# Late messages of a relational attention pass on GpSimd, extras summed in PSUM, and a last pass of 416 gathers

## The chip, the cores and the metric

The kernel runs on one core of a Trainium2 chip. Its time is device microseconds of one execution; three runs of the kernel before gave 4621.99, 4628.44 and 4644.43 us, median 4628.44. One further execution was taken by the hardware profiler. Engine names in the profile: PE is TensorE (PEld its weight loads), DVE VectorE, ACT ScalarE, POOL GpSimd, SP SyncE.

## The reference, cut to what matters

Four message-passing layers over the same graph of 3125 nodes (256 features) and 50000 edges, each behind a layer norm with relu, each added to its input. The change touches the third and the fourth:

```python
# third layer: relational attention, 8 relations, 4 heads of 64
h_stack = jnp.einsum('ni,rdi->rnd', x, W)
h_src = h_stack[edge_type, src].reshape(-1, 4, 64)
h_dst = h_stack[edge_type, dst].reshape(-1, 4, 64)
attn = leaky_relu(sum(h_src * a_src, -1) + sum(h_dst * a_dst, -1), 0.2)
attn = softmax(attn, axis=0)               # over all edges, per head
out = segment_sum((h_src * attn[:, :, None]).reshape(-1, 256), dst, N)

# fourth layer: distance attention, 4 heads
score = a_s[:, src] + a_d[:, dst] + aw_e[:, None] * elem[None, :] + ab[:, None]
w = jnp.exp(-relu(score / 20.0))
pooled = segment_sum(w * feats[:, dst], src, N);  row_sum = segment_sum(w, src, N)
out = pooled / row_sum
```

## The kernel before, in words

The nodes lie in 25 tiles of 128 rows (T = 25). A sort at the start brings the edges into units of 128 edges that share one tile of target nodes. For the relational pass there are NU = 468 units: 393 (NC1) that are gathered, and 75 (KD, three for each tile: R3) extras, which hold leftovers and are copied from a DRAM store that the first 75 units filled. For the last pass there are NC2 units, rounded up to a multiple of the turn U3 = 20: 420.

Each of the five engines runs its own program in order. The generator `walk` writes these programs: step k of a program handles, for every lag l named in it, unit k - l; three dozen units (UR = 36) make a turn of a hardware loop, and the last `static` turns are written out straight. Engines meet by counting semaphores alone (`wait_ge`, `then_inc`; `upto(n)` is the count after unit n).

The relational pass (`relational_attention`, second block; lines 1906 to 2143), for unit n:

- GpSimd (line 1915) gathers 128 rows of 260 numbers into slot n mod 36 of G, once the message of unit n - 36 is made. For extras SyncE does it with a straight copy (line 1941).
- ScalarE makes the one-hot matrix of the edges' rows in the tile in two operations (lines 1014 and 1020, steps n and n + 1). TensorE turns it (line 1954, n + 1), ScalarE copies it out of PSUM (line 2000, n + 2), TensorE multiplies it with the attention terms of the tile's nodes (line 1968, n + 4).
- For every group of twelve units (GR) VectorE runs the softmax chain with a running maximum, on the steps behind the group's last unit: `picked` (2099, 5), `summed` and `masked` (2106 and 2108, 6), `leaky` (2113, 7), `most` (2119, 8), with a transpose on TensorE (1973, 9) `diag` and `total` (2123 and 2126, 10), a spreading matmul on TensorE (1978, 11) and `high`, `fall` and `shifted` (2131 to 2142, 11 and 12); ScalarE takes the exponentials (2014 and 2016, 14).
- VectorE multiplies the gathered rows with the weights: the message (line 2091, step n + 26, ring of 6). TensorE sums the messages into node rows with the one-hot (line 1959, n + 27), VectorE adds the sum to the accumulator of the tile (line 2085, n + 28). Before the first unit of a group the accumulator is rescaled (2077 for gathered units, one tile; 2064 for groups that hold extras only, four tiles at once).

SyncE also loads the records of the last pass into SBUF, in 12 parts, part i behind the message of unit 30 i (line 1930), ahead of the copies of the extras.

The last pass (`distance_attention`; lines 2293 to 2412) works likewise on one relation: gathers into a ring of U3 slots (`gather_rows`, line 1036; a slot is free when its message is made), score in batches of Q3 = 5 units (lines 2399, 2403, 2371, 2375), message (2409, step n + 7), aggregation (2347, n + 9) and add (2391, n + 12).

Of the kernel before, what the change touches and what calls it, by code (L numbers as in the profile page):

```python
# [22 lines left out]
P = 128  # L23
# [16 lines left out]
U3, Q3 = 20, 5  # L40
# [27 lines left out]
EMPTY2 = NC2 // 3  # L68
# [143 lines left out]
def build(nc, x, src, dst, edge_attr_32, edge_attr_64, edge_type_3, edge_type_8, edge_weight,  # L212
# [49 lines left out]
    with top:  # L262
# [1480 lines left out]
        def relational_attention(W3, aw, awe, ab, factor):  # L1743
            WC = D + 2 * NH
            ctx = ExitStack()
            with ctx:
# [110 lines left out]
                with ExitStack() as pctx:  # L1857
# [23 lines left out]
                    ps_a = [ps(pctx, f"ps_a{b}", [P, D]) for b in range(2)]  # L1881
                    ps_m = ps(pctx, "ps_m", [P, 2 * P])

# [4 lines left out]
                    def extras_only(c):  # L1888

                        return isinstance(c[0], int) and c[0] // GR > MIXED  # L1890

# [14 lines left out]
                    with nc.Block() as block:  # L1906
                        @block.gpsimd
                        def _(pool):
                            for n in range(NC1):
                                s = n % UR  # L1910
                                if n >= UR:
                                    pool.wait_ge(sem("msg"), upto(n - UR))
                                    if n - UR < KD:
                                        pool.wait_ge(sem(f"g_out{s}"), n // UR * 16)
                                pool.indirect_dma_start(G[:, s, :], None, rel_d, bass.IndirectOffsetOnAxis(  # L1915
                                    ap=idx[:, 1, n:n + 1], axis=0)).then_inc(sem(f"sw_g{s}"), 16)

                        @block.sync
                        def _(sp):
# [5 lines left out]
                            PART = NC2 // GR  # L1925
                            rows = rec2_d[0:NC2 * P, :].rearrange("(j p) w -> p j w", p=P)
                            with nc.sync.Fori(0, GR) as i:

                                sp.wait_ge(sem("msg"), upto(i * (UR - 6)))
                                sp.dma_start(meta2[:, ds(i * PART, PART), :], rows[:, ds(i * PART, PART), :]).then_inc(sem("meta2_in"), 16)  # L1930
                            for s in range(UR):
                                sp.wait_ge(sem(f"g_out{s}"), -(-(KD - s) // UR) * 16)
                            for k in range(KD):
# [6 lines left out]
                                sp.wait_ge(sem("msg"), upto(n - UR))  # L1940
                                sp.dma_start(G[:, n % UR, :], kept_d[ds(at[k % BACK], P), :]).then_inc(sem(f"x_in{n % UR}"), 16)
                            sp.wait_ge(sem("meta2_in"), GR * 16)

                        @block.tensor
                        def _(pe):
# [3 lines left out]
                            for c1, c4, c9, c11, c27 in walk(nc.tensor, TURNSR, 1, 4, 9, 11, 27, width=UR):  # L1949
                                if c1:  # L1950
                                    n, i, s = c1
                                    pe.wait_ge(sem("hot"), upto(n))
                                    pe.wait_ge(sem("hotT_sb"), upto(n - 2))
                                    t_.transpose(ps_t[s % 2][:], hot[:, s, :], ident[:]).then_inc(sem("hotT"), 1)
                                if c27:
                                    n, i, s = c27
                                    pe.wait_ge(sem("msg"), upto(n))
                                    pe.wait_ge(sem("acc"), upto(n - 2))
                                    t_.matmul(ps_a[s % 2][:], hot[:, s, :], msg[:, s % RING, :],  # L1959
                                              start=True, stop=True).then_inc(sem("agg"), 1)  # L1960
                                if c4:
# [3 lines left out]
                                    if s % GR == 0:  # L1965
# [3 lines left out]
                                              adT[:, ds(b), :].rearrange("p t c -> p (t c)"), start=True, stop=True).then_inc(sem("ad_e"), 1)  # L1969
                                if ends_group(c9):  # L1970
                                    g, q, _ = group(c9)
                                    pe.wait_ge(sem("most"), upto(g))
                                    t_.transpose(ps_m[0:NH, 0:P], most[:, q, :], ident[:]).then_inc(sem("turned"), 1)
                                if ends_group(c11):
                                    g, q, _ = group(c11)
# [6 lines left out]
                        def _(act):  # L1982
                            credit(act, "dist", "hot", "hotT_sb", "ga", "fell", "w")
                            for c0, c1, c2, c5, c14, c28 in walk(nc.scalar, TURNSR, 0, 1, 2, 5, 14, 28, width=UR, static=TURNSR - LASTT):
                                if c28 and at_first_extra(c28):
# [4 lines left out]
                                if c1:  # L1990
# [19 lines left out]
                                if ends_group(c14):  # L2010
                                    g, q, chunks = group(c14)
                                    act.wait_ge(sem("fall"), upto(g))
                                    tiles_in = slice(0, TILES if extras_only(c14) else 1)
# [5 lines left out]
                        def _(dve):  # L2019
# [18 lines left out]
                            bucket = Buckets(nc, mybir.EngineType.DVE, bmap[0:1, 0, :], T - 1, 28, width=UR, part=GR)  # L2038
                            for c5, c6, c7, c8, c10, c11, c12, c26, c28 in walk(nc.vector, TURNSR, 5, 6, 7, 8, 10, 11, 12, 26, 28, width=UR, static=TURNSR - LASTT):
                                if c28:  # L2040
                                    n, i, s = c28
                                    b = bucket(c28)
                                    to = accr[:, ds(b), :]
                                    if at_first_extra(c28):
# [12 lines left out]
                                    if s % GR == 0 and extras_only(c28):  # L2057


                                        g, q = group(c28)[:2]  # L2060
                                        dve.wait_ge(sem("fell"), upto(g))
                                        dve.wait_ge(sem("acc"), upto(n - 1))
# [7 lines left out]
                                    elif s % GR == 0:  # L2070


                                        g, q = group(c28)[:2]
# [9 lines left out]
                                    dve.wait_ge(sem("agg"), upto(n))  # L2083
                                    dve.wait_ge(sem("acc"), upto(n - 1))
                                    v.tensor_tensor(to, ps_a[s % 2][:].unsqueeze(1), to, ALU.add).then_inc(sem("acc"), 1)  # L2085
                                if c26:
                                    n, i, s = c26
                                    dve.wait_ge(sem("agg"), upto(n - RING))
                                    if s % GR == 0:
                                        dve.wait_ge(sem("w"), upto(group(c26)[0]))  # L2090
# [4 lines left out]
                                if ends_group(c5):  # L2095
                                    g, q, chunks = group(c5)
                                    dve.wait_ge(sem("summed"), upto(g - PARTS))
                                    dve.wait_ge(sem("ad_e"), upto(c5[0]))
                                    v.tensor_tensor(picked[:, q, :, :, 0:R8], ps_d[q][:].rearrange("p j (h r) -> p j h r", h=NH),
                                                    of_rel[:, chunks, :].unsqueeze(2).to_broadcast([P, GR, NH, R8]), ALU.mult).then_inc(sem("picked"), 1)  # L2100
                                if ends_group(c6):
                                    g, q, chunks = group(c6)
# [7 lines left out]
                                if ends_group(c7):  # L2110
                                    g, q, chunks = group(c7)
# [3 lines left out]
                                if ends_group(c8):  # L2115
                                    g, q, chunks = group(c8)
# [3 lines left out]
                                if ends_group(c10):  # L2120
                                    g, q, _ = group(c10)
# [5 lines left out]
                                if ends_group(c11):  # L2127
                                    g, q, _ = group(c11)
# [3 lines left out]
                                if ends_group(c12):  # L2132
                                    g, q, chunks = group(c12)
                                    dve.wait_ge(sem("high"), upto(g))
                                    dve.wait_ge(sem("rescaled"), upto(g - PARTS))
                                    if extras_only(c12):
# [371 lines left out]
```

## Time and profile before

| | us |
|---|---|
| profiled execution | 4632.12 |
| its span, first to last instruction | 4630.3 |
| median of three runs (lowest, highest) | 4628.44 (4621.99, 4644.43) |
| relational pass, first gather to last gather | 3354.4 to 3857.0 |
| last pass, first gather to last gather | 4058.4 to 4588.2 |

| engine | busy us | share of the span |
|---|---|---|
| PE | 3773.9 | 82% |
| PEld | 3123.2 | 67% |
| DVE | 3277.1 | 71% |
| ACT | 1878.0 | 41% |
| POOL | 3088.7 | 67% |

Busy shares are means over stages with different limits, so the rows further down are taken from the two passes alone. A PE that is shown busy is not PE at its peak, since the ends of matmuls are modelled. The chain of waits in the page covers only the last few microseconds (the final normalisation on VectorE).

### The profile page before, as it was taken

Reading aid. Unit: us, or ns where it says so; the run is one execution under the profiler, and the core shown is the slowest. Engines: PE = TensorE matmul, PEld = TensorE weight load, DVE = VectorE, ACT = ScalarE, POOL = GpSimd, SP = SyncE. Lnnn points to the kernel's source line nnn. Section 1 sums busy time; section 2 is a strip of 40 time slices with the busy share of each in tenths; the row PEclk is TensorE's granted clock in tenths of the full one; section 3 lists DMA queues with packets and bytes.
Section 4 is the critical chain, followed back from the end, with each engine's and each line's share of the span. In section 5 each row is a group of like instructions: output and inputs, shape, how many; then the busy total and the mean of one; then the engine's idle time right before and its main releaser. Section 6 shows DMA issues by size and latency. Waiting matters only on the chain. (4 is left out here: it accounts for less than half of the span.)

```text
span 4630.3 us, 102500 instructions
## 1 busy us (share of the span) xinstructions
PE 3773.9 (82%) x20832; PEld 3123.2 (67%) x20833; DVE 3277.1 (71%) x9282; ACT 1878.0 (41%) x5451; POOL 3088.7 (67%) x3178
## 2 busy tenths in 40 slices
PE   6699996899879898788998667779877878578886
PEld 3477765788768777687876566667666666366664
DVE  7688885677758788577887667873267778655665
ACT  0477761221124333243334000022266767277774
POOL 0277776777667777677776777767777772077774
PEclk9999998999989999899999778898979899787777
DMA  1244446756527455274551977743474444044444
GB/s 49 86 149 151 149 148 166 177 138 164 138 78 214 124 158 155 59 221 119 157 158 45 313 217 227 242 125 107 133 191 106 106 105 123 24 109 108 109 109 99
DMA packets 643803, 643.12 MB, mean 139 GB/s; under 512 B 314355, under 2 KB 549678, under 8 KB 643534
## 3 DMA queue, kind: packets, MB, share of 16 engines
q0 software_dynamic: 145840, 374.54, 28.8%
q1 hardware_dynamic: 443486, 213.49, 17.4%
q10 hardware_dynamic: 54336, 53.65, 3.3%
q14 instruction: 106, 0.87, 0.1%
q8 instruction: 35, 0.57, 0.1%
HBM read 470.22 MB, written 170.26 MB: 138 GB/s over the span
## 5 line engine op out<-in xcount | busy, mean ns | idle before, releaser
L1036 POOL DMA_INDIRECT G<-h_dram,idx x1572 | 1526.8, 971 | 528.3 <-issue 363.8
L1270 PEld LDWEIGHTS ps_a<-hotm,msg 128*128 128x128 f32 x4716 | 684.2, 193 | 183.6 <-DVE arena L1382 68.0
L1270 PE MATMUL ps_a<-hotm,msg 128*128 128x128 f32 x4716 | 724.5, 281 | 81.4 <-DVE arena L1382 81.0
L1258 PE MATMUL ps_e<-nnw,attT 128*128 128x256 f32 x2358 | 723.8, 390 | 62.1 <-DVE prodm L1375 34.7
L1382 DVE TENSOR_TENSOR arena<-ps_a,arena 128x256 f32 x1404 | 587.2, 418 | 207.6 <-PE ps_a L1270 100.0
L1036 POOL DMA_INDIRECT G<-feat_dram,idx x420 | 403.2, 960 | 328.0 <-POOLq L242 200.4
L712 POOL DMA_INDIRECT rec_dram<-rec,pos x392 | 392.3, 1001 | 316.9 <-ACT rec L591 219.7
L1304 ACT ACTIVATE msg<-prodm 128x256 f32<-128x256 f32 x786 | 327.3, 417 | 636.6 <-DVE prodm L1375 612.0
L726 POOL DMA_INDIRECT rec_dram<-rows,place x392 | 380.2, 970 | 199.8 <-issue 134.1
L1915 POOL DMA_INDIRECT arena<-rel_dram,idx x393 | 384.2, 977 | 126.8 <-issue 82.3
L1258 PEld LDWEIGHTS ps_e<-nnw,attT 128*128 128x128 f32 x2358 | 369.8, 195 | 84.5 <-DVE prodm L1375 42.9
L2347 PE MATMUL ps_a<-msg,hotm 128*128 128x260 f32 x840 | 362.4, 523 | 76.6 <-DVE arena L2391 74.0
L1587 PE MATMUL ps_a<-arena 128*128 128x128 f32 x1572 | 282.3, 335 | 127.4 <-DVE arena L1621 118.2
L624 PE MATMUL ps_g<-W,silu 128*128 128x256 f32 x1568 | 368.7, 380 | 0.8 <-ACT silu L601 0.8
L1014 ACT ACTIVATE dist<-iota,arena 128x128 f32<-128x128 f32 x888 | 356.6, 402 | 30.0 <-ACTq L285 20.5
L1959 PE MATMUL ps_a<-msg,hT 128*128 128x256 f32 x936 | 341.8, 451 | 30.5 <-DVE msg L2091 28.2
L1375 DVE TENSOR_TENSOR prodm<-G,ps_e 128x256 f32<-128x256 f32 x786 | 322.9, 411 | 57.6 <-PE ps_e L1258 25.4
L1587 PEld LDWEIGHTS ps_a<-arena 128*128 128x128 f32 x1572 | 245.2, 235 | 160.8 <-DVE arena L1621 71.1
L624 PEld LDWEIGHTS ps_g<-W,silu 128*128 128x128 f32 x1568 | 289.0, 190 | 45.2 <-ACT silu L601 1.2
L1290 ACT COPY attT<-ps_t 32x128 f32<-32x128 f32 x393 | 99.8, 254 | 424.8 <-PE ps_t L1250 398.1
L2085 DVE TENSOR_TENSOR arena<-ps_a,arena 128x256 f32 x468 | 197.7, 422 | 97.8 <-PE ps_a L1959 85.1
L1621 DVE TENSOR_TENSOR arena<-ps_a,arena 128x256 f32 x468 | 195.6, 418 | 68.1 <-issue 48.3
(365 smaller groups left out, 7490.6 us busy)
## 6 DMA issues: line engine op xcount, KB each, us to landing
gate<-rec_dram SPq DMA_DIRECT2D x126, 384.0 KB
G<-msg_dram SPq DMA_DIRECT2D x300, 128.0 KB
msg_dram<-msg ACTq DMA_DIRECT2D x270, 128.0 KB
rel_dram<-stage SPq DMA_DIRECT2D x25, 1040.0 KB
G<-h_dram,idx POOLq DMA_INDIRECT x1572
aT<-edge_attr SPq DMA_DIRECT2D x98, 128.0 KB
msg_dram<-arena ACTq DMA_DIRECT2D x90, 128.0 KB
attT<-attT_dram SPq DMA_DIRECT2D x74, 144.0 KB
```

The costliest lines, as they stand in the source:

```text
L624: last = t.matmul(ps_g[q][:, j, :], silu[:, b, h, j, q, :], W2[:, h, :], start=False, stop=(h == DH - 1), skip_group_check=True)
L712: pool.indirect_dma_start(rec_d, bass.IndirectOffsetOnAxis(ap=pos[:, b, j:j + 1], axis=0), rec[:, b, j, :], None).then_inc(sem(f"sw_rec{b ...
L726: pool.indirect_dma_start(rec2_d, bass.IndirectOffsetOnAxis(ap=place2[:, n:n + 1], axis=0), rows2[:, n, :], None).then_inc(sem(f"sw_r{n % ...
L1014: nc.scalar.activation(dist[:, s % 2, :], iota[:, 0:P], ACT.Abs, bias=column, scale=-1.0).then_inc(sem("dist"), 1)
L1036: pool.indirect_dma_start(G[:, n % width, :], None, table, bass.IndirectOffsetOnAxis(ap=idx[:, which, n:n + 1], axis=0)).then_inc(sem(f"sw ...
L1258: t.matmul(ps_e[s % BANKS][:], attT[:, s // HU, s % HU, :], nnw[:], start=True, stop=True).then_inc(sem("ew"), 1)
L1270: last = t.matmul(ps_a[s % BANKS][:, h, :], of[:, h * P:(h + 1) * P], hot[:, s, :], start=True, stop=True)
L1382: v.tensor_tensor(to, ps_a[s % BANKS][:].rearrange("p h n -> p (h n)").unsqueeze(1), to, ALU.add).then_inc(sem("acc"), 1)
L1587: last = nc.tensor.matmul(ps_a[s % BANKS1][:, h, :], of[:, h * P:(h + 1) * P], hot[:, s, :], start=True, stop=True)
L1915: pool.indirect_dma_start(G[:, s, :], None, rel_d, bass.IndirectOffsetOnAxis(ap=idx[:, 1, n:n + 1], axis=0)).then_inc(sem(f"sw_g{s}"), 16)
L1959: t_.matmul(ps_a[s % 2][:], hot[:, s, :], msg[:, s % RING, :], start=True, stop=True).then_inc(sem("agg"), 1)
L2347: t_.matmul(ps_a[s % 4][:], hot[:, s, :], msg[:, s % 4, :], start=True, stop=True).then_inc(sem("agg"), 1)
```

## The change

In the relational pass: the messages of the units from OURS = 372 on are made by GpSimd, behind its last gather. Units of groups that hold extras only (from PURE = 396 on) get their one-hots from VectorE, six at a time (HOTS, two tiles of three units); the three matmuls of a tile accumulate in one half of a PSUM bank, two tiles share a bank, and VectorE adds both at once. The softmax steps lie closer together (lags 5, 5, 6, 6, 8, 9, 9 in place of 5, 6, 7, 8, 10, 11, 12, the exponentials at 11 in place of 14), and messages, aggregation and adds lie two steps further back (28, 29, 30). TensorE's last three turns are written out straight, as those of ScalarE and VectorE are already. The records of the last pass come in 13 parts. In the last pass a turn is 16 units in place of 20 and a batch 4 in place of 5, so that 416 units are gathered in place of 420; the sort's fill of the record table goes in four pieces in place of three.

```diff
-U3, Q3 = 20, 5
+U3, Q3 = 16, 4
-EMPTY2 = NC2 // 3
+EMPTY2 = NC2 // 4
+PARTS2 = 13
...
-                    ps_a = [ps(pctx, f"ps_a{b}", [P, D]) for b in range(2)]
+                    ps_a = [ps(pctx, f"ps_a{b}", [P, 2, D]) for b in range(2)]
+                    PURE = (MIXED + 1) * GR
+                    HOTS = 2 * R3
+                    OURS = round_up(NC1 - 29, GR)
...
# GpSimd, behind the gathers
+                            for n in range(OURS, NU):
+                                s = n % UR
+                                pool.wait_ge(sem("agg"), upto(n - RING))
+                                if n % GR == 0:
+                                    pool.wait_ge(sem("w"), upto(n // GR))
+                                nc.gpsimd.tensor_tensor(msg[:, s % RING, :].rearrange("p (h d) -> p h d", h=NH),
+                                                        G[:, s, 0:D].rearrange("p (h d) -> p h d", h=NH),
+                                                        LG[:, n, :].unsqueeze(2).to_broadcast([P, NH, HD]),
+                                                        ALU.mult).then_inc(sem("late_msg"), 1)
...
# SyncE
-                            with nc.sync.Fori(0, GR) as i:
+                            with nc.sync.Fori(0, PARTS2) as i:
...
-                                sp.wait_ge(sem("msg"), upto(n - UR))
+                                if n - UR < OURS:
+                                    sp.wait_ge(sem("msg"), upto(n - UR))
+                                else:
+                                    sp.wait_ge(sem("late_msg"), n - UR - OURS + 1)
...
# TensorE
-                            for c1, c4, c9, c11, c27 in walk(nc.tensor, TURNSR, 1, 4, 9, 11, 27, width=UR):
+                            for c1, c4, c7, c9, c29 in walk(nc.tensor, TURNSR, 1, 4, 7, 9, 29, width=UR, static=TURNSR - LASTT):
...
+                                if c29 and extras_only(c29):
+                                    n, i, s = c29
+                                    pair, at = divmod(n - PURE, HOTS)
+                                    pe.wait_ge(sem("late_msg"), n - OURS + 1)
+                                    if at == 0 and pair < 2:
+                                        pe.wait_ge(sem("acc"), upto(PURE - 1))
+                                    elif at == 0:
+                                        pe.wait_ge(sem("pairs"), pair - 1)
+                                    t_.matmul(ps_a[pair % 2][:, at // R3, :], hot[:, s, :], msg[:, s % RING, :],
+                                              start=(at % R3 == 0), stop=(at % R3 == R3 - 1)).then_inc(sem("agg"), 1)
...
# ScalarE
-                            for c0, c1, c2, c5, c14, c28 in walk(nc.scalar, TURNSR, 0, 1, 2, 5, 14, 28, ...):
+                            for c0, c1, c2, c5, c11, c30 in walk(nc.scalar, TURNSR, 0, 1, 2, 5, 11, 30, ...):
-                                if c0:
+                                if c0 and not extras_only(c0):
                                     one_hot_distance(act, c0, row[:, ds(c0[0])], dist)
...
# VectorE
-                            for c5, c6, c7, c8, c10, c11, c12, c26, c28 in walk(nc.vector, TURNSR, 5, 6, 7, 8, 10, 11, 12, 26, 28, ...):
+                            for c0, picks, sums, leaks, tops, tips, rises, falls, c28, c30 in walk(nc.vector, TURNSR, 0, 5, 5, 6, 6, 8, 9, 9, 28, 30, ...):
+                                if c0 and extras_only(c0) and c0[2] % HOTS == 0:
+                                    n, i, s = c0
+                                    dve.wait_ge(sem("agg"), upto(n + HOTS - 1 - UR))
+                                    one_hots(v, row[:, n:n + HOTS], hot[:, s:s + HOTS, :], iota[:, 0:P])
...
+                                    if extras_only(c30):
+                                        pair, at = divmod(n - PURE, HOTS)
+                                        if at == HOTS - 1:
+                                            dve.wait_ge(sem("agg"), upto(n))
+                                            to = accr[:, AHEAD + 2 * pair:AHEAD + 2 * pair + 2, :]
+                                            v.tensor_tensor(to, ps_a[pair % 2][:], to, ALU.add).then_inc(sem("pairs"), 1)
+                                    else:
+                                        dve.wait_ge(sem("agg"), upto(n))
+                                        dve.wait_ge(sem("acc"), upto(n - 1))
+                                        v.tensor_tensor(to, ps_a[s % 2][:, 0:1, :], to, ALU.add).then_inc(sem("acc"), 1)
-                                if c26:
+                                if c28 and not pool_makes(c28):
```

## Rows read from the trace of the kernel before

**Rows 1.** One line's instructions, both gathers: times, duration in ns, first and last start.

```profile
L1915 POOL DMA_INDIRECT arena<-rel_dram,idx x393: 942/946/2540, 3354.4 to 3857.0; - x197
...
L1036 POOL DMA_INDIRECT G<-feat_dram,idx x420: 940/946/1186, 4058.4 to 4588.2; - x140
```

**Rows 2.** Stretches: length; busy us of PE, PEld, DVE, ACT, POOL; clock, DMA.

```profile
3500.00:3600.00 100.00, 79.71 (x412) 65.88 (x411) 74.53 (x234) 69.56 (x255) 75.93 (x80) 0.90 0.47 107
3858.00:3900.00 42.00, 36.11 (x196) 29.52 (x197) 36.90 (x115) 32.02 (x125) 0.00 (x0) 0.96 0.50 129
3904.90:3918.10 13.20, 11.10 (x63) 9.06 (x63) 12.09 (x37) 10.23 (x39) 0.00 (x0) 1.00 0.44 121
3932.00:3943.00 11.00, 10.49 (x40) 8.98 (x39) 7.04 (x24) 4.24 (x17) 0.00 (x0) 0.53 0.00 0
4200.00:4300.00 100.00, 86.97 (x391) 68.51 (x390) 59.26 (x188) 72.57 (x265) 76.12 (x79) 0.77 0.44 108
```

**Rows 3.** Waits: total us, times, longest; relational pass, last pass, 3858 to 3945.

```profile
POOL arena L1915 <- DVE msg L2091: 37.2, 122, 0.3
...
POOL G L1036 <- DVE msg L2409: 42.3, 139, 0.3
...
PEld ps_d L1968 <- issue: 5.1, 6, 1.0
```

**Rows 4.** Timeline of the relational pass's end: start, us, engine, line, what.

```profile
3862.42 0.28 ACT L2009 COPY picked<-arena 128x48 f32<-128x48 f32 x1 [0.83 <-DMA arena<-rel_dram,idx]
...
3862.96 0.55 DVE L2099 TENSOR_TENSOR picked<-ps_d,of_rel 128x384 f32<-128x384 f32 x1
...
3913.41 0.31 PE L1954 MATMUL ps_t<-ident,hT 128*128 128x128 f32 x1
...
3914.13 0.31 PE L1954 MATMUL ps_t<-ident,hT 128*128 128x128 f32 x1
...
3946.60 0.55 DVE L2099 TENSOR_TENSOR picked<-ps_d,of_rel 128x384 f32<-128x384 f32 x1
...
3968.51 0.42 DVE L2085 TENSOR_TENSOR arena<-ps_a,arena 128x256 f32 x1 [0.24 <-PE ps_a L1959]
```

**Rows 5.** Timeline of the last pass's end, last score and last add.

```profile
4597.72 0.18 DVE L2403 TENSOR_TENSOR score<-score,G 128x20 f32<-128x20 f32 x1 [3.53 <-DMA G<-feat_dram,idx]
...
4604.60 0.43 DVE L2391 TENSOR_TENSOR arena<-ps_a,arena 128x260 f32 x1 [0.39 <-PE ps_a L2347]
```

**Rows 6.** Groups by line, whole span: busy us, mean ns of one, idle before.

```profile
L2091 DVE TENSOR_TENSOR msg<-arena,LG 128x256 f32<-128x256 f32 x468 | 195.1, 417 | 2.7 <-ACT LG L2016 2.7
...
L1025 DVE TENSOR_TENSOR hotm<-iota,meta 128x1152 f32<-128x1152 f32 x52 | 70.4, 1354 | 2.5 <-issue 2.0
```

**Rows 7.** Groups by line on GpSimd, each shape apart.

```profile
L391 POOL IOTA arena<- 128x270 f32 x1 | 0.6, 607 | 0.0
```

**Rows 8.** Groups by line in 3904.9 to 3918.1, one group of twelve units.

```profile
L2091 DVE TENSOR_TENSOR msg<-arena,LG 128x256 f32<-128x256 f32 x13 | 5.4, 414 | 0.0
L2085 DVE TENSOR_TENSOR arena<-ps_a,arena 128x256 f32 x12 | 5.1, 422 | 1.0 <-PE ps_a L1959 0.5 <-issue 0.3
...
L2064 DVE TENSOR_TENSOR arena<-arena,fall 128x1024 f32<-128x1024 f32 x1 | 1.2, 1219 | 0.0
L2106 DVE TENSOR_REDUCE logit<-picked 128x48 f32<-128x432 f32 x1 | 0.6, 594 | 0.0
...
L2067 DVE COPY under<-high 128x16 f32<-128x16 f32 x1 | 0.2, 169 | 0.0
...
L2131 DVE TENSOR_TENSOR high<-high,ps_m 128x4 f32<-128x4 f32 x1 | 0.2, 158 | 0.1
```

**Rows 9.** One line's instructions on SyncE: copies of extras; landing of the record parts.

```profile
L1941 SPq FUSED_REGOPS  x75: 37/37/43, 3842.9 to 3926.3; - x75
...
DMA to landing us min/median/max: 5.0/5.3/9.0
```

More of the change, by code:

```diff
@@ L1890, in extras_only, with pool_makes @@
                         return isinstance(c[0], int) and c[0] // GR > MIXED
+                    def pool_makes(c):
+                        return isinstance(c[0], int) and c[0] >= OURS
                     def tiles_of(g):
@@ L1969, in _ @@
                                               adT[:, ds(b), :].rearrange("p t c -> p (t c)"), start=True, stop=True).then_inc(sem("ad_e"), 1)
+                                if ends_group(c7):
+                                    g, q, _ = group(c7)
+                                    pe.wait_ge(sem("most"), upto(g))
+                                    t_.transpose(ps_m[0:NH, 0:P], most[:, q, :], ident[:]).then_inc(sem("turned"), 1)
                                 if ends_group(c9):
                                     g, q, _ = group(c9)
[L1972 to L1975, printed above, removed]
                                     pe.wait_ge(sem("total"), upto(g))
@@ L2037, in _ @@
                             dve.wait_ge(sem("of_rel"), 1)
[L2038 to L2044, printed above, removed]
+                            bucket = Buckets(nc, mybir.EngineType.DVE, bmap[0:1, 0, :], T - 1, 30, width=UR, part=GR)
+                            for c0, picks, sums, leaks, tops, tips, rises, falls, c28, c30 in walk(nc.vector, TURNSR, 0, 5, 5, 6, 6, 8, 9, 9, 28, 30, width=UR,
+                                                                                    static=TURNSR - LASTT):
+                                if c0 and extras_only(c0) and c0[2] % HOTS == 0:
+                                    n, i, s = c0
+                                    dve.wait_ge(sem("agg"), upto(n + HOTS - 1 - UR))
+                                    one_hots(v, row[:, n:n + HOTS], hot[:, s:s + HOTS, :], iota[:, 0:P])
+                                if c30:
+                                    n, i, s = c30
+                                    if not extras_only(c30):
+                                        b = bucket(c30)
+                                        to = accr[:, ds(b), :]
+                                    if at_first_extra(c30):
                                         dve.wait_ge(sem("under"), upto(MIXED))
@@ L2070, in _ @@
                                     elif s % GR == 0:
-                                        g, q = group(c28)[:2]
+                                        g, q = group(c30)[:2]
                                         dve.wait_ge(sem("fell"), upto(g))
```

77 lines of the change are left out of this document (40 added, 37 removed).

## The prediction

> **What bounds the kernel now.** I read the page first, then the stretches by stage, then who waits for whom in the two passes that the change touches, and last the timeline of the end of the relational pass. The profiled execution took 4632.1 us (span 4630.3); the three runs shown have a median of 4628.4.
>
> In the relational pass the gathers set the pace until they run out. The first starts at 3354.4, the last at 3857.0 [rows 1], 393 of them, so one every 502.6 / 392 = 1.282 us, and no other engine is full in that stretch: DVE is busy 74.5 of 100 us, ACT 69.6 [rows 2]. GpSimd waits 122 times for a message to free a slot, but never over 0.3 us [rows 3]. After 3857 there is no gather left, and the remaining units come from DRAM in straight copies. Now VectorE is the fullest engine: 36.9 of 42 us, and in one group of twelve units 12.1 of 13.2 [rows 2]. The twelve-unit rhythm is seen in the first softmax step, from 3862.96 (units 384 to 395) to 3946.60 (units 456 to 467): six groups in 83.6 us, 13.9 us each; the pass's last add starts at 3968.51 and ends at 3968.9 [rows 4]. TensorE falls to its lower clock once in this stretch (0.53 granted over 11 us) [rows 2].
>
> The last pass is paced by its gathers throughout: 420 from 4058.4 to 4588.2, one every 529.8 / 419 = 1.264 us [rows 1], with GpSimd never held longer than 0.3 us [rows 3].
>
> **The change part by part.**
>
> *Last pass.* Four units fewer (420 to 416) are four gathers of 1.264 us: -5.1 us. What could take it back is the smaller ring: 16 slots instead of 20. A message is issued seven steps behind its unit, so nine units of cover are left where thirteen were, 11.4 us against 16.4 us, for a wait that today never bites. Batches of four instead of five add a fifth more of the small score operations to VectorE and ScalarE, which are busy 59 and 73 of 100 us there [rows 2]: hidden; if that cover were gone it would be 0.2 us a batch at most. The drain (last gather 4588.23, last score 4597.72, last add 4604.60 [rows 5]) keeps its landing and loses one message: about -0.5, bounds -1 to +1. Taken: -5.
>
> *Steady part of the relational pass (units 0 to 371).* Softmax steps move up by up to three units, messages, aggregation and adds move back by two. Nothing is added, so while the gathers pace it the time is 0. What is used up is cover: a gather waits for the message 36 units earlier, which was 26 units behind and is now 28, so ten units of cover (12.8 us) become eight (10.3 us). Taken 0, bounds 0 to +4 (a start two units later, some gathers held).
>
> *Messages 372 to 467 to GpSimd.* VectorE loses 96 messages of 0.417 us. GpSimd gets 96 of unknown price: no two-input operation on it is in this trace. Bounds: below, VectorE's own 0.417 [rows 6]; above, GpSimd's pace for a gather, 1.282 [rows 1]. The nearest row in elements is the index pattern of 128x270 in 0.607 us [rows 7]; I take 0.65, as two inputs are to be read. The wait it adds stands behind the last gather: GpSimd has nothing else queued, TensorE waits for the messages. The first can't start before 3858.0 (last gather's end), perhaps only when that gather has landed, which ScalarE saw at 3862.42 [rows 4]: +3 us taken, 0 to +5.
>
> *Extras (units 396 to 467) in the bank.* Three matmuls now add up in PSUM and VectorE folds two tiles with one add of 512 columns: between 0.422 us (256) and 1.219 us (1024) that is 0.69 us, twice a group, in place of twelve of 0.422 [rows 8]. The one-hots move from ScalarE (two operations a unit) to VectorE, six at a time: 768 columns where 1152 take 1.354 us [rows 6], so 0.90 in proportion; 0.95 taken.
>
> *Sum for one group of twelve.* VectorE: 2 x 0.95 + 2 x 0.69 + rescale 1.22 + 0.17 + ten softmax steps (from 0.594 to 0.158) 2.8 [rows 8] = 7.5 us, from 12.1. ScalarE loses most of its 10.2 us [rows 2]. GpSimd: 12 x 0.65 = 7.8. TensorE, which is unchanged: the closest two transposes stand 0.72 us apart [rows 4], 12 x 0.72 = 8.6, and a reload of bucket numbers of 0.85 a group (5.1 us in six [rows 3]) and about 0.5 for the two small softmax matmuls: 10.0. So TensorE becomes the bound. It runs its program in order and still waits for the softmax steps and the one-hots of VectorE twice a group; for these I add 1.5 us (bounds 0 and 3.2, where 3.2 leaves no gain beside the group of 13.2 in [rows 2]). Six groups: 6 x 11.5 = 69, and 1.5 for one stretch at the lower clock: 70.5 instead of 83.6, -13.
>
> *Drain.* From the last first-step (3946.60) to 3968.9 are 22.3 us, because VectorE has 24 messages and adds left. With GpSimd the 24 messages are 15.6 us, and a matmul and an add of 0.7 each and a little waiting make 17.3: -5.
>
> *SyncE.* The records of the last pass are loaded in 13 parts, the last behind message 360 instead of 330, and ahead of the copies of the extras, which began at 3842.9 [rows 9]. That message is there about 3 us after that (unit 360 for 357); a part lands in a median of 5.3 us [rows 9]. The first copies are needed at 3862: hidden, by over 8 us; without that cover 5 us. Four fills of the record table instead of three at the very start: hidden, 0 to 0.5. TensorE's last three turns become straight code: 0, bounds -1 to +2.
>
> *Total.* -5 (last pass) + 3 - 13 - 5 (relational) = -20 us. From the profiled execution that is 4612, from the median 4608. **Forecast 4610 us**, with 4602 to 4618 for this case alone.
>
> **A rule that speaks against it.** GpSimd's gathers show no price of running beside VectorE: VectorE's message, which reads two operands from SBUF, takes 0.414 us without gathers [rows 8] and 0.417 over the whole pass [rows 6]. The Trainium skill (SBUF — State Buffer, "Who interferes with whom") says that a VectorE instruction with two SBUF inputs and a GpSimd instruction that reads SBUF exclude each other for the whole instruction, while one that only writes is not held. By that rule the gathers tell nothing about the new messages, and no run here shows it yet; it is the first rival.
>
> **Rivals.**
>
> 1. *GpSimd's messages and VectorE's SBUF-only operations take turns.* Per group VectorE has 2 x 0.95 (one-hots) + 1.22 + 0.17 (rescale) and four small ones of about 0.19: 4.1 us. With 7.8 us of messages that is 11.9 us serial, and each of eight operations can find a message of 0.65 under way, half of it on average: 2.6 us more for VectorE, part of it seen by TensorE: 13 us. The groups gain about 0.9 us each (-5), the drain 3, the start loses 3: -5, and -5 from the last pass: 4618 from the median, 4610 to 4632. For it: both engines are busy two thirds of the time. Against: nothing in the trace.
> 2. *GpSimd becomes the pace, slower than before.* At t us a message the pass ends at 3858 + 3 + 96 t + 1.5. It passes the old 3968.9 and the 5 us of the last pass at t = 1.16. At the upper bound, 1.282, it ends at 3985.6: +17 - 5 = +12, 4640; with rival 1's turns on top (0.35 a unit) up to 4674. For it: GpSimd needs 1.28 for each gather [rows 1]. Against: the row of 0.607 for 270 elements.
> 3. *TensorE's waits vanish with VectorE's load.* Groups at 10.0 to 10.3 us with no low-clock stretch: another 8 us less, 4600, 4592 to 4604. For it: VectorE has 4 us free in each group. Against: the steps of the softmax chain stay in order on three engines.
> 4. *The last pass doesn't shorten*, because 16 slots hold gathers back: each turn of 16 that costs 0.2 us or more takes the 5 us back, 4613 to 4620. Against: 9 units of cover.
>
> **Chances.** Forecast 0.48; rival 1 0.27; rival 2 0.08; rival 3 0.13; rival 4 0.04. About 0.5% (23 us) is what a measurement of this kernel can tell from no change, so faster means under 4605.3: a third of the forecast's case (0.15) and all but a little of rival 3 (0.12), with a little of rival 1: 0.30. Slower means over 4651.6: a third of rival 2, 0.04. The rest is within: 0.66. The range, with the later half of rival 1 and the earlier part of rival 3 in it: 4597 to 4636.
>
> **What the profile after would show.** Right: the message line on GpSimd with starts 0.7 to 1.0 apart after 3858; group rhythm of the first softmax step near 11.5 us; VectorE's busy share in the tail near two thirds; TensorE waiting little for messages; relational end about 3954; 416 gathers in 526 us. Wrong: message starts over 1.1 us apart, or VectorE's rescale and one-hots stretched beyond 1.22 and 0.95 (rival 1); gathers of the last pass waiting over 0.3 us for messages (rival 4); a rhythm still at 13 us with GpSimd idle between messages (the softmax chain sets it, not an engine's load).

## The result and the profile after

The changed kernel took 4680.67 us (median of 5 runs, 4673.51 to 4682.70), the kernel before 4628.44 beside it: ratio 1.0107, 95% interval 1.0086 to 1.0128. It is slower, by some 50 us, where 4610 was forecast, and the time lies above the range. The profiled execution of the changed kernel took 4682.7 us (span 4680.9), so the two profiled executions differ by 50.6 us, about as much as the medians (52.2), and can be compared stretch by stretch.

The gathers of the two passes in the changed kernel (columns as in [rows 1]; the indented line is idle time of GpSimd before relational gathers until VectorE's message, us and times):

```profile
L1923 POOL DMA_INDIRECT arena<-rel_dram,idx x393: 941/947/2529, 3355.0 to 3895.5; - x197
...
  DVE msg L2143: 80.4, 128
...
L1037 POOL DMA_INDIRECT G<-feat_dram,idx x416: 942/949/1212, 4112.3 to 4639.9; - x139
```

The relational gathers now take 540.5 us instead of 502.7 [rows 1]: 38 us are lost where the forecast had nothing. Stretches of the changed kernel, one of the steady part and the six groups of the tail (columns as in [rows 2]):

```profile
3500.00:3600.00 100.00, 75.59 (x372) 60.70 (x373) 70.90 (x214) 63.87 (x231) 67.98 (x72) 0.88 0.39 95
3913.60:3999.80 86.20, 70.76 (x376) 60.65 (x375) 51.47 (x119) 21.36 (x88) 47.26 (x73) 0.85 0.35 96
```

In the same 100 us GpSimd issues 72 gathers instead of 80, and every engine is less busy than in [rows 2]: nobody has more work, so something holds them all. Waits of the changed kernel from the first to the last relational gather (total us, times, longest):

```profile
PEld ps_a L1997 <- DVE msg L2143: 114.0, 110, 2.6
...
DVE arena L2137 <- issue: 81.4, 30, 3.6
POOL arena L1923 <- issue: 80.5, 264, 0.3
POOL arena L1923 <- DVE msg L2143: 80.4, 128, 1.6
```

GpSimd's waits for a message come to 1.6 us each at the longest, where [rows 3] had 0.3. TensorE waits 114 us for messages, and VectorE stands idle 30 times before an add without a reason that the view can name ("issue"), 81 us in all. One such gap on VectorE's timeline (start, length, engine, line, what, idle time before):

```profile
3638.97 0.42 DVE L2137 TENSOR_TENSOR arena<-ps_a,arena 128x256 f32 x1 [0.23 <-PE ps_a L1997]
3639.31 0.41 DVE L2143 TENSOR_TENSOR msg<-arena,LG 128x256 f32<-128x256 f32 x1
3642.25 0.42 DVE L2137 TENSOR_TENSOR arena<-ps_a,arena 128x256 f32 x1 [2.53 <-issue]
```

Register instructions are not counted as busy, so the gap must be looked for by its line, the reload of twelve bucket numbers in `Buckets`. First the kernel before, then the changed one, 3400 to 3960 (PEldq is TensorE's own reload, DVEq VectorE's):

```profile
L188 PEldq TENSOR_LOAD <-bmap x37: 337/851/1122, 3399.6 to 3940.2; - x37
L188 DVEq TENSOR_LOAD <-bmap x37: 845/849/1145, 3414.3 to 3954.1; - x37
```

```profile
L189 PEldq TENSOR_LOAD <-bmap x34: 845/849/1020, 3400.0 to 3954.5; - x34
L189 DVEq TENSOR_LOAD <-bmap x33: 2721/2729/3501, 3399.2 to 3936.6; - x33
```

VectorE's load of the same twelve numbers went from 0.85 to 2.73 us; TensorE's, whose distance was not changed, stayed at 0.85. The difference in the code is where the load starts: `(s + lag) % 12 == 0` gives starts at numbers 8, 20, 32 with VectorE's add at distance 28 (a multiple of four numbers, 16 bytes) and at 6, 18, 30 with distance 30 (8 bytes beside it). Counted with its reloads, VectorE is taken up for 87 of the 100 us shown above (70.9 and six loads of 2.73), where it was 80 before (74.5 and seven loads of 0.85). Whether this sum or the single stop of 2.7 us sets the slower pace, no run tells apart.

The whole profiled difference by stretches, from the gather and add rows of each trace (us; "aligned" is the first experiment, "best" the ninth):

| stretch | before | after | aligned | best |
|---|---|---|---|---|
| up to the first relational gather | 3354.4 | 3355.0 | 3360.6 | 3349.8 |
| first to last relational gather | 502.7 | 540.5 | 501.3 | 502.7 |
| to the first softmax step of units 384 to 395 | 5.9 | 18.1 | 5.1 | 5.8 |
| six groups | 83.6 | 86.2 | 83.5 | 76.7 |
| to the end of the last add | 22.3 | 16.6 | 16.6 | 15.3 |
| to the first gather of the last pass | 89.4 | 95.8 | 95.7 | 88.4 |
| first to last gather of the last pass | 529.9 | 527.7 | 526.2 | 525.6 |
| to the end of the span | 42.1 | 41.0 | 41.1 | 40.7 |

Of the edits only the four fills of the record table in place of three, and experiment 1's copy of the bucket table, lie in the first line; the kernels of experiments 4 to 10, alike up to there, spread from 3349.8 to 3358.6 us in it, so it tells nothing of the change.

### The profile page after: what moved, and what is told of

It is laid out like the page before. It is cut to its first block and busy times, and to the rows that moved or that the text cites. A ratio compares the mean times of both kernels' runs of the same rounds, so it can differ in the third digit from the quotient of the medians.

```text
span 4680.9 us, 102196 instructions
## 1 busy us (share of the span) xinstructions
PE 3778.5 (81%) x20812; PEld 3120.2 (67%) x20813; DVE 3252.8 (69%) x9170; ACT 1847.8 (39%) x5335; POOL 3150.9 (67%) x3270
## 5 line engine op out<-in xcount | busy, mean ns | idle before, releaser
L1037 POOL DMA_INDIRECT G<-h_dram,idx x1572 | 1527.8, 972 | 526.2 <-issue 361.6
L1383 DVE TENSOR_TENSOR arena<-ps_a,arena 128x256 f32 x1404 | 587.1, 418 | 205.9 <-PE ps_a L1271 95.3
L1997 PE MATMUL ps_a<-msg,hT 128*128 128x256 f32 x792 | 298.6, 464 | 119.7 <-DVE msg L2143 111.6
L1015 ACT ACTIVATE dist<-iota,arena 128x128 f32<-128x128 f32 x812 | 326.0, 402 | 25.0 <-ACTq L286 21.3
L2137 DVE TENSOR_TENSOR arena<-ps_a,arena 128x256 f32 x396 | 167.2, 422 | 142.3 <-issue 86.2
L2006 PEld LDWEIGHTS ps_d<-adT,hotT 128*128 128x128 f32 x936 | 207.2, 228 | 64.9 <-issue 30.6
```

Of the source, the lines that this page charges most:

```text
L1015: nc.scalar.activation(dist[:, s % 2, :], iota[:, 0:P], ACT.Abs, bias=column, scale=-1.0).then_inc(sem("dist"), 1)
L1037: pool.indirect_dma_start(G[:, n % width, :], None, table, bass.IndirectOffsetOnAxis(ap=idx[:, which, n:n + 1], axis=0)).then_inc(sem(f"sw ...
L1383: v.tensor_tensor(to, ps_a[s % BANKS][:].rearrange("p h n -> p (h n)").unsqueeze(1), to, ALU.add).then_inc(sem("acc"), 1)
```

## Experiments

Each ratio is to runs of the kernel before taken beside the experiment: 4637.82 us for experiments 1 to 4, 4638.05 for 5 to 8, 4630.73 for 9 to 11.

Theory A: the start of VectorE's bucket load costs it all. Theory B: messages two units later leave the gathers too little cover, whatever a load costs.

**1. The change with VectorE's table shifted by two numbers**, so that its loads start at multiples of four again:

```diff
+ shifted_map = sb(ctx, "shifted_map", [1, NU + 4], I32)
+ vmap = shifted_map[0:1, 2:2 + NU]
+ step(v.tensor_copy(vmap, bmap[0:1, 0, :]))
- bucket = Buckets(nc, mybir.EngineType.DVE, bmap[0:1, 0, :], T - 1, 30, width=UR, part=GR)
+ bucket = Buckets(nc, mybir.EngineType.DVE, vmap, T - 1, 30, width=UR, part=GR)
```

> The changed kernel, with one edit: VectorE reads its bucket numbers in the relational pass from a copy of the table that starts two words later. Its loads of twelve numbers then start at words 8, 20, 32 (a multiple of 16 bytes) and no longer at 6, 18, 30. Theory A (the load of a start off the 16-byte grid takes 2.73 us in the trace after, where it took 0.85 before, and this makes VectorE the pace of the steady part): loads back at 0.85 us, one gather every 1.28 us in place of 1.38, last gather near 3857 in place of 3895, total 4622 to 4636. Theory B (messages two units later leave gathers too little cover, whatever the loads take): loads may get shorter, but gathers still wait up to 1.6 us for messages, last gather near 3890, total 4672 to 4682.

Measured: 4633.18 us against 4637.82 for before, ratio 0.9991 (0.9982 to 1.0001). The loads, and VectorE's idle time before its adds, first to last gather:

```profile
L189 DVEq TENSOR_LOAD <-shifted_map x30: 846/851/1321, 3406.7 to 3847.5; - x30
```

```profile
DVE arena L2140 <- issue: 8.8, 14, 0.7
```

A's 50 us are there; with messages still at distance 28 the gathers take 501.3 us. What the change was to bring is not.

**2. The kernel before with the same shift**, its loads now at 10, 22, 34; nothing else is edited:

```diff
- bucket = Buckets(nc, mybir.EngineType.DVE, bmap[0:1, 0, :], T - 1, 28, width=UR, part=GR)
+ bucket = Buckets(nc, mybir.EngineType.DVE, vmap, T - 1, 28, width=UR, part=GR)
```

> The kernel before, with one edit: VectorE reads its bucket numbers in the relational pass from a copy of the table that starts two words later, so its loads of twelve start at words 10, 22, 34 (8 bytes off the 16-byte grid) instead of 8, 20, 32. Theory A: each of 39 loads takes 2.7 us in place of 0.85; the steady part slows to 1.34 to 1.40 us a gather, and the end gets 1.9 us slower per group: total 4655 to 4690. Theory B: no change, 4622 to 4634.

Measured: 4681.72 us, ratio 1.0094 (1.0075 to 1.0112), 44 us more.

```profile
L188 DVEq TENSOR_LOAD <-shifted_map x28: 2721/2732/3446, 3397.6 to 3842.4; - x28
```

Two numbers' shift of a table makes the kernel before as slow as the changed one. B is out: the later messages alone cost nothing (experiment 1), and the shift costs 44 us without them.

The two agree in the total, not in the place. From the first relational gather to the first softmax step of units 384 to 395 it takes 543.2 us here, 34.6 more than before, with gathers 1.33 us apart (1.34 to 1.40 expected); the changed kernel takes 558.6 there, 52.2 more than the aligned one. The rest of the loss lies in the tail here (six groups 95.4 us for 83.6, last step to last add 26.6 for 22.3), where the kernel before goes on reloading for every group and the changed one does not. So the same loads cost more in the changed kernel; whether its later messages, its closer softmax steps or something else makes them dearer was not tried.

**3. The last pass alone**: the kernel before with `U3, Q3 = 16, 4`, `EMPTY2 = NC2 // 4` and 13 record parts.

> The kernel before with the last pass's part of the change alone: turns of 16 units, batches of 4, 416 gathers, records in 13 parts. Forecast: 4 gathers of 1.264 us fewer, 4623 (4620 to 4626). Rival (16 slots hold gathers back): gathers of the last pass wait over 0.3 us for messages, 4628 to 4640.

Measured: 4629.72 us, ratio 0.9982 (0.9972 to 0.9992), some 8 us less (4 to 13), where 5 were forecast. So the aligned change gained at most what its last pass gives alone; the relational tail gave nothing.

**4. The change with the distances 26, 27, 28 of before** for message, aggregation and add:

```diff
- for c1, c4, c7, c9, c29 in walk(nc.tensor, TURNSR, 1, 4, 7, 9, 29, width=UR, static=TURNSR - LASTT):
+ for c1, c4, c7, c9, c29 in walk(nc.tensor, TURNSR, 1, 4, 7, 9, 27, width=UR, static=TURNSR - LASTT):
```

In the same way VectorE's 28 and 30 become 26 and 28, its `Buckets` 28, and ScalarE's 30 becomes 28.

> The changed kernel with messages, aggregation and adds at lags 26, 27, 28 again (the softmax steps stay drawn together, late messages stay on GpSimd). VectorE's loads start at words 8, 20, 32 again. Theory A and theory B both: steady part back at 1.28 us a gather, total 4620 to 4636. If it equals the aligned variant within 4 us, the two units are worth nothing by themselves; if it is still near 4680, neither theory holds and the softmax steps drawn together are the cause.

Measured: 4631.54 us, ratio 0.9985 (0.9975 to 0.9994); the loads take 0.85 us again. It is within 2 us of the aligned variant, so by its own expectation the two units are worth nothing by themselves. It is the base of the next four, which ask where the tail's gain went. The timeline of one tail group, from the aligned change:

```profile
3920.19 0.31 PE L1980 MATMUL ps_t<-ident,hT 128*128 128x128 f32 x1
...
3920.90 0.31 PE L1980 MATMUL ps_t<-ident,hT 128*128 128x128 f32 x1
...
3924.59 0.24 DVE L2174 TENSOR_REDUCE most<-logit 128x4 f32<-128x48 f32 x1
3924.75 0.95 DVE L1026 TENSOR_TENSOR hT<-iota,arena 128x768 f32<-128x768 f32 x1
...
3924.89 0.27 PE L2014 MATMUL ps_m<-ident,most 128*4 128x128 f32 x1 [0.95 <-DVE most L2174]
...
3925.75 0.33 PE L1980 MATMUL ps_t<-ident,hT 128*128 128x128 f32 x1 [0.59 <-DVE hT L1026]
...
3930.20 0.45 PE L1980 MATMUL ps_t<-ident,hT 128*128 128x128 f32 x1
...
3931.59 0.45 PE L1980 MATMUL ps_t<-ident,hT 128*128 128x128 f32 x1
```

TensorE's transposes stand 0.71 us apart, then it waits for VectorE's `most` (0.95) and one-hots (0.59), and a little later its units stand 1.39 us apart: the lower of its two clocks (1.2 for 2.4 GHz). Over the six groups the granted clock is 0.92 before, 0.86 in the aligned change, and its waits there are:

```profile
PEld ps_a L2000 <- POOL msg L1933: 4.6, 4, 1.2
PEld ps_t L1980 <- DVE hT L1026: 3.6, 7, 0.8
PEld ps_m L2014 <- DVE most L2174: 3.2, 3, 1.1
...
PEld ps_m L2019 <- DVE total L2181: 1.4, 2, 0.7
```

That view's eight lines sum to 17.6 us: 12.8 for other engines and 4.8 of "issue", read here as its own bucket reloads. As an estimate the group time closes with them (the waits are those of weight loads, which can overlap a matmul that still runs): TensorE's own work is 6 x (12 x 0.72 + 0.5) = 54.8, as in the prediction; the waits 17.6; and a mean clock of 0.86 means 28% of 83.5 us at half speed, 23.4 us in which 11.7 are lost. Together 84.1, measured 83.5.

Theory T: TensorE's waits and clock set the tail. Theory U: GpSimd's messages set it.

**5. The base with the one-hots of extras two units earlier**:

```diff
- if c0 and extras_only(c0) and c0[2] % HOTS == 0:
-     n, i, s = c0
+ if c0 and isinstance(c0[0], int) and PURE <= c0[0] + 2 < NU and (c0[0] + 2) % HOTS == 0:
+     n, s = c0[0] + 2, (c0[2] + 2) % UR
```

> The kernel with the messages two units earlier again (its tail groups take 14 us although no engine is full) with one edit: VectorE draws the six one-hots of the extras two units earlier, ahead of the first softmax step instead of behind it. Theory T (in the tail TensorE sets the pace; it waits for VectorE's one-hots and softmax steps, and runs at its lower clock after such waits): the waits of the transposes for the one-hots (4.5 us over the four last groups) go, low-clock time with them; groups near 13 us, 4 to 8 us less, about 4625. Theory U (GpSimd's messages, taking turns with VectorE, set the pace): groups stay near 14 us and the time within 2 us of 4631.

Measured: 4631.73 us against 4638.05, ratio 0.9986 (0.9977 to 0.9996): no change to the base. TensorE's waits in its six groups:

```profile
PEld ps_m L2011 <- DVE most L2171: 10.3, 4, 2.8
PEld ps_a L1997 <- POOL msg L1930: 5.7, 5, 1.3
```

The wait for the one-hots is gone (3.5 us in the base), and the wait for `most`, now queued behind them on VectorE, has taken its place (10.3 us, 5.5 in the base). T's number failed.

**6. The base with the softmax distances of before**: VectorE 5, 6, 7, 8, 10, 11, 12, TensorE 9 and 11, ScalarE 14.

> The same base with the softmax steps at the distances that they have in the kernel before (5, 6, 7, 8, 10, 11, 12 on VectorE, 9 and 11 on TensorE, 14 on ScalarE), so each step on one engine stands a unit or more behind the one it needs on another. Theory T: TensorE's waits for the two small softmax matmuls (8.9 us over the four last groups) go; groups near 12.5 us, 6 to 10 us less, about 4623. Theory U: no change, within 2 us of 4631.

Measured: 4629.48 us, ratio 0.9982 (0.9973 to 0.9991). Alone it can't be told from the base, and T's number failed here too: the waits for the two small matmuls are gone, those for the one-hots went from 3.5 to 12.5 us.

**7. Both edits.**

> Both edits together: one-hots two units ahead and softmax distances of the kernel before. Theory T: TensorE is left with its own work, 10 to 11 us for a group, and hardly falls to the lower clock; 12 to 18 us less than the base, about 4615. Theory U: within 3 us of 4631.

Measured: 4626.51 us, ratio 0.9973 (0.9963 to 0.9982). That is some 5 us less than the base, a third of what T gave, and the intervals overlap. In the profiled executions the six groups take 79.1 us for 81.0 in the base, both at a clock of 0.89. Together the waits of TensorE's weight loads in the six groups come to 16.7 us in the base and to 19.4, 17.1 and 15.3 in experiments 5 to 7: the edits moved the waits and did not take them away. So these runs neither show T nor rule it out: that TensorE's waits and clock set the tail stays a reading of the rows.

**8. The base with the late messages on VectorE.**

> The same base with the 96 late messages on VectorE again instead of GpSimd; everything else stays (extras added in the bank, one-hots of extras on VectorE, softmax steps drawn together). Theory T: VectorE has 7.5 + 12 x 0.42 = 12.5 us for a group, still under 14, so TensorE's waits grow a little: 0 to +8 us, 4631 to 4639. Theory U: the stretched small operations (0.2 to 0.6 us each) and GpSimd's turns go, 3 to 8 us less.

Measured: 4640.57 us, ratio 1.0006 (0.9997 to 1.0015), about 10 us slower than the base. U is out: GpSimd's messages help, by 10 us; six groups take 91.0 us without them and 81.0 with them. But this run showed something else: from the last add to the first gather of the last pass it takes 88.9 us, as before (89.4), where the changed kernel and experiments 1 and 4 to 7 take 93.6 to 96.3. VectorE's timeline at the end of the block, before and after:

```profile
3968.51 0.42 DVE L2085 TENSOR_TENSOR arena<-ps_a,arena 128x256 f32 x1 [0.24 <-PE ps_a L1959]
3976.31 0.17 DVE L2156 COPY most<-high 128x4 f32<-128x4 f32 x1 [7.37 <-PEq L242]
```

```profile
4015.73 0.69 DVE L2133 TENSOR_TENSOR arena<-ps_a,arena 128x512 f32<-128x512 f32 x1 [2.67 <-PE ps_a L1988]
4029.13 0.17 DVE L2208 COPY most<-high 128x4 f32<-128x4 f32 x1 [12.71 <-PEq L243]
```

GpSimd's instructions that end the block, in the changed kernel (a drain is the instruction by which an engine closes a block):

```profile
L1914 POOLq EVENT_SEMAPHORE  x2: 17/17/17, 4021.7 to 4021.8; - x2
...
L1914 POOLq DRAIN  x1: 9326/9326/9326, 4012.3 to 4012.3; - x1
```

GpSimd's drain ends at 4021.6. Its last message starts at 4014.3 and ends at 4014.9: the drain ends 6.7 us later, and so it does in all of experiments 1 and 4 to 7. VectorE's last add was done at 4016.4. Before, GpSimd's drain ended at 3865.4, under the tail.

Theory D: this drain is what the block's end waits for. Rival E: the longer end has another cause.

**9. Experiment 7 with the last twelve messages on VectorE** (`on_pool(n)` is `n < NU - GR`; each engine's late messages have a semaphore of their own).

> The best version so far (messages two units earlier, one-hots two units ahead, softmax distances of before) with the last twelve messages (units 456 to 467) on VectorE instead of GpSimd. Theory D: at the end of the pass all engines wait for GpSimd's drain, which ends 6.7 us after its last message in every run with messages on GpSimd; with its last message some 9 us before the end the drain lies beside VectorE's messages, and from the last add to the next block's first VectorE instruction it takes 7.4 us as before instead of 12.7: 5 us less, ratio about 0.996. Rival E: the longer block change comes from something else (more straight code, for one) and stays at 12.7; the time stays within 2 us of the base, 0.9973.

Measured: 4613.47 us against 4630.73, ratio 0.9966 (0.9952 to 0.9979). It beats both kernels: it is 17 us under the runs of before beside it. VectorE's timeline at the block's end:

```profile
3949.63 0.69 DVE L2142 TENSOR_TENSOR arena<-ps_a,arena 128x512 f32<-128x512 f32 x1 [1.18 <-PE ps_a L1997]
3957.93 0.17 DVE L2217 COPY most<-high 128x4 f32<-128x4 f32 x1 [7.61 <-PEq L243]
```

7.6 us for 12.7: D holds. The profile gives it 5 us; the ratios of experiments 7 and 9, each to its own runs of before, give 3, with intervals that overlap.

**10. The same with messages 432 to 459 shared in turn**, the last eight on VectorE (`n < NU - 3 * GR or n < NU - 8 and n % 2 == 0`).

> The same with messages 432 to 459 made in turn by GpSimd (even) and VectorE (odd), and the last eight on VectorE. Theory D: as for the run with the last twelve, and since the drain of 15 us goes at GpSimd's 0.65 a message where two engines would need half, up to 4 us less again: ratio 0.995 to 0.996. Rival: the two engines read SBUF in turns, or TensorE's 0.72 a unit sets it, and sharing gives nothing over the last twelve alone.

Measured: 4617.32 us, ratio 0.9970 (0.9957 to 0.9982). Sharing gives nothing over experiment 9; last step to last add takes 16.8 us, not less than 15.3. TensorE's weight loads wait 6.9 us for VectorE's messages in this stretch, 3.5 in experiment 9, so sharing put VectorE in GpSimd's place; what sets the stretch stays open.

**11. The kernel before with only the last message on GpSimd.**

> The kernel before with one message of 468, the last, made by GpSimd. Theory D: its drain then ends 6.7 us after that message, some 5 us after VectorE's last add: 5 us slower than before, ratio 1.001, with 12 to 13 us from the last add to the next block's first VectorE instruction where before has 7.4. Rival E: 7.4 us as before and no change in the time.

Measured: 4635.91 us, ratio 1.0010 (1.0001 to 1.0019).

```profile
3968.77 0.42 DVE L2092 TENSOR_TENSOR arena<-ps_a,arena 128x256 f32 x1 [0.21 <-DVE arena L2092]
3978.48 0.17 DVE L2163 COPY most<-high 128x4 f32<-128x4 f32 x1 [9.28 <-PEq L242]
```

One message of 0.6 us makes the block's end 1.9 us longer (9.3, not the 12 to 13 expected: this message was ready 4.8 us ahead of the last add's end). Again the drain ends 6.7 us after the message, at 3971.1, and VectorE's next instruction comes 7.4 us behind the drain's end. It is 7.4 to 7.5 us in every kernel where the drain ends after the last add, and 7.4 to 7.6 us behind the last add in the others: the block waits for whichever ends last. Rival E is out. Of the 5 us that the medians differ by, the drain explains 1.9; the rest lies within the interval (0.5 to 9 us).

## Why the prediction was wrong

1. *The step that failed*: "Nothing is added, so while the gathers pace it the time is 0", for the steady part. The moved add took its bucket load along; the load's start moved off the 16-byte grid and each cost 1.88 us more: 34 loads, 64 us of VectorE's time. Experiment 1, which puts the start right, is 48 us faster than the changed kernel by the medians and 54 by the two ratios; experiment 2 loses 44 us with 40 such loads. The prediction counted TensorE's reload and never VectorE's. The signs were in the trace of before. The last pass loads ten numbers at a time, so its starts lie on the grid and 8 bytes beside it in turn, and on VectorE's line there the loads spread widely, while the eights of the changed kernel, all on it, don't (first before, then after):

```profile
L188 DVEq TENSOR_LOAD <-bmap x42: 599/1090/2339, 4074.0 to 4591.7; - x42
```

```profile
L189 DVEq TENSOR_LOAD <-bmap x52: 363/600/619, 4127.9 to 4643.2; - x52
```

In an earlier layer of the kernel before, loads of nine (distance 8 in turns of 18) start 4, 8, 12 and 0 bytes beside the grid in turn; three of four take 2.07 us and the fourth 0.85 (1540 to 1856):

```profile
L188 DVEq TENSOR_LOAD <-bmap x35: 845/2065/2089, 1549.7 to 1848.4; - x35
```

So any start beside the grid is slow, and the kernel before already pays it in other passes; what that costs in time was not tried.

2. *Six groups, 70.5 us forecast*: 86.2, and 83.5 with aligned loads. The load of the engines was right, by group from the changed kernel's tail (3905 to 4016):

```profile
L1930 POOL TENSOR_TENSOR msg<-arena,LG 128x256 f32<-128x256 f32 x96 | 63.5, 671 | 55.0 <-PE ps_a L1997 26.4 <-PE ps_a L1988 25.2
...
L1026 DVE TENSOR_TENSOR hT<-iota,arena 128x768 f32<-128x768 f32 x12 | 11.7, 973 | 0.0
...
L2133 DVE TENSOR_TENSOR arena<-ps_a,arena 128x512 f32<-128x512 f32 x12 | 8.2, 686 | 13.4 <-PE ps_a L1988 13.4
```

Messages 0.67 for 0.65, one-hots 0.97 for 0.95, pair adds 0.69 for 0.69. By the rows TensorE did become the bound (no experiment shows it: see 5 to 7). Its bucket reloads took 4.8 us (5.1 forecast). Mis-sized were its waits for other engines (12.8 us, 9 forecast) and above all its lower clock (11.7 us lost, 1.5 forecast): it falls in four of the six groups. The forecast also misread the kernel before, whose clock fell in two groups and not once:

```profile
3875.30:3890.40 15.10, 12.62 (x63) 10.31 (x63) 12.78 (x40) 11.01 (x44) 0.00 (x0) 0.89 0.43 115
...
3930.10:3946.60 16.50, 14.31 (x56) 11.88 (x56) 12.28 (x37) 5.23 (x20) 0.00 (x0) 0.69 0.00 0
```

3. *Drain of the pass*: 22.3 to 16.6, -5.7 for -5. The size was right; that GpSimd's pace sets it is not shown (experiment 10). *Start on GpSimd*, +3: in the aligned change the first message starts at 3862.8, 1.0 us after the start of the last gather; the term was not there. In the changed kernel it starts 11.5 us after, within the 18.1 us of the table.

4. *The block's end*: not in the sum at all, +5.3 us of GpSimd's drain. With the drain of the pass it cancels.

5. *Last pass*, -5: -8 alone, within its interval. In experiment 3 the gathers of the last pass stand 1.262 us apart, not more than before; rival 4 is out.

6. *Rivals.* 1 is real in the rows and small in the time: messages stretch up to 1.6 us, but GpSimd stands idle 55 us between them, nearly all of it until TensorE frees a slot, and without its messages the kernel is slower (experiment 8). So the rule behind it holds (last section) and did not decide the time. 2 and 3 are out: 0.67 a message, TensorE's waits stayed. None named the load, so the chance given to slower (0.04) rested on a list that lacked it.

## What to carry to other kernels

When a step is moved by some units, everything that its helper does with the unit's index moves too: look up the helper's register loads, on each engine, and where in memory they start. A gap that a view gives to "issue" is to be looked up by line, since register instructions and drains are not counted as busy. An engine that gets work near the end of a block must be done early enough for its drain.

## What the runs showed of the hardware

- A load of twelve numbers into registers takes 0.85 us where it starts at a multiple of 16 bytes and 2.73 us 8 bytes beside it, on the same engine; ten take about 1.1 and 2.3, nine 0.85 and 2.07, eight on the grid 0.60. By these rows a number costs 0.23 us beside the grid (2.73 / 12, 2.3 / 10, 2.07 / 9), whether it starts 4, 8 or 12 bytes beside it.
- GpSimd's drain at a block's end is done 6.7 us after its last message, in all nine kernels with messages on it. In the four without, it is done 7.0 to 7.5 us after the end of its last gather, where it lies under the tail.
- GpSimd and VectorE hold each other up by kind of operation. Rows of the changed kernel's tail:

```profile
L2108 DVE TENSOR_TENSOR arena<-arena,fall 128x1024 f32<-128x1024 f32 x6 | 7.6, 1270 | 0.0
L2158 DVE TENSOR_REDUCE logit<-picked 128x48 f32<-128x432 f32 x7 | 4.2, 603 | 1.3 <-DVE picked L2151 0.5
...
L2111 DVE COPY under<-high 128x16 f32<-128x16 f32 x6 | 3.1, 513 | 0.0
...
L2160 DVE TENSOR_TENSOR logit<-logit,arena 128x48 f32<-128x48 f32 x7 | 2.9, 407 | 0.2
```

The copy takes 0.51 us for 0.17 and the rescale 1.27 for 1.22, while the reduction stays at 0.60 for 0.59 [rows 8]; the small add of two SBUF tiles takes 0.41. In experiment 8, where VectorE makes these messages and GpSimd does nothing in the tail, the same operations take 1.22, 0.21 and 0.17 us, as before (3864 to 3975):

```profile
L2099 DVE TENSOR_TENSOR arena<-arena,fall 128x1024 f32<-128x1024 f32 x6 | 7.3, 1218 | 0.0
...
L2151 DVE TENSOR_TENSOR logit<-logit,arena 128x48 f32<-128x48 f32 x7 | 1.5, 208 | 0.2
...
L2102 DVE COPY under<-high 128x16 f32<-128x16 f32 x6 | 1.0, 168 | 0.0
```

The Trainium skill (SBUF — State Buffer, "Who interferes with whom") says that copies, which can run in a two-port mode, contend with GpSimd, that operations with two inputs from SBUF contend with GpSimd's reads, and that reductions never do on this chip; these rows agree.
